# Who issues which load, store and preload in the stage before attention, in a pre-norm layer kernel on eight cores

### What does this kernel compute?

```python
def layer(x):
    z = layernorm(x)
    q, k, v = z @ Wq.T, z @ Wk.T, z @ Wv.T          # 16 heads of 64
    q = q * cos - roll(q, 1, axis=-1) * sin          # k alike
    a = softmax(q @ k.T / 8) @ v
    x = x + a @ Wo.T
    # w -> round(w / mean|w|) clipped to -1..1, times mean|w|
    # rows -> 8 bits by their largest value
    h = gelu(bitlinear(layernorm(x), w1, b1))        # 1024 -> 4096
    return x + bitlinear(h, w2, b2)                  # 4096 -> 1024
```

### What was edited?

- In the first stage x from row tile 8 on and w1 are loaded from ScalarE's program instead of SyncE's; w1 comes in 32 pieces of 512 KB in four buffers, and its sums are spread over row blocks 1 to 6.
- SyncE issues the first stage's stores alone: the V stores of a row block go between the K and Q stores of the next one, three after each unit (all eight at once in the last block).
- The weights of V arrive in two halves by columns; the tables of cosines in three pieces; the small constant matrices in another order, with separate semaphores. In the last row block all K units come before the V units, and the bound for the exponent is computed amid the V units.
- K, Q and V of attention's first block are loaded before the barrier by GpSimd (the last four key tiles of V by SyncE), so SyncE starts attention with blocks 1 and 2.
- Wo is converted to bf16 in scratch by GpSimd's queue at weight chunk 64 of attention instead of at row tile 8 of the first stage.
- VectorE waits for the two biases at its first use of them, not at the start of attention.

```diff
+        Kp = [mk(st_all, f"Kp{i}", [128, S], BF16) for i in range(2)]
+        Qp = [mk(st_all, f"Qp{i}", [128, 512], BF16) for i in range(2)]
+        Vp = [mk(st_all, "Vp0", [128, NKT, 128], BF16)]
+        DK = [SM["dK0"], SM["dK1"]]
+        DV = [SM["dV0"], SM["dV1"]]
...
-        w1a = [mk(st_A, f"w1a{i}", [128, 2048]) for i in range(2)]
-        junk = mk(st_A, "junk", [128, 2048], BF16)
+        w1a = [mk(st_A, f"w1a{i}", [128, 1024]) for i in range(4)]
...
+        def v_unit(v):
+
+            tb, r = divmod(v, 8)
+            if tb in (0, NTB - 1):
+                return tb, r % 4, r // 4
+            return tb, r // 2, r % 2
+
+        def kv_pair(e, b, sem):
+            qb, m = divmod(b, NP)
+            e.dma_start(out=Kp[b % 2][:],
+                        in_=kscr[2 * m:2 * m + 2].rearrange(
+                            "h a f s -> (h a f) s")).then_inc(sem, 16)
+            e.dma_start(out=Qp[b % 2][:],
+                        in_=qscr[2 * m:2 * m + 2, :, :,
+                                 qb * 512:(qb + 1) * 512].rearrange(
+                            "h a f s -> (h a f) s")).then_inc(sem, 16)
+
         @block.sync
         def _(e):
+            def load_rot(lo, hi, sem):
+                e.dma_start(out=cos_s[:, lo:hi], in_=cosT[:, lo:hi]
+                            ).then_inc(sem, 16)
+                e.dma_start(out=sin_s[:, lo:hi], in_=sinT[:, lo:hi]
+                            ).then_inc(sem, 16)
+
+            def store_kq(n):
+                tb, kind, i = KQ[n]
+                scr = kscr if kind == "k" else qscr
+                e.wait_ge(SM["vKR"], n + 1)
+                for part in range(2):
+                    e.dma_start(
+                        out=scr[4 * i:4 * i + 4, part, :,
+                                tb * 512:(tb + 1) * 512],
+                        in_=kcs[n % 6][:, part, :],
+                    ).then_inc(KSEM[n % 6], 16)
+
+            def store_v(tb, m, sem):
+                e.dma_start(out=vscr[m, :, 4 * tb:4 * tb + 4, :],
+                            in_=vst[tb % 2][:, m, :, :]).then_inc(sem, 16)
+
             e.dma_start(out=eye_f[:], in_=eyef).then_inc(SM["dEYF"], 16)
             for i in range(4):
                 e.dma_start(out=xs[i][:], in_=x_tm[i * 128:(i + 1) * 128, :]
                             ).then_inc(XSEM[i], 16)
-            e.dma_start(out=cos_s[:, 0:512], in_=cosT[:, 0:512]
-                        ).then_inc(SM["dCS"], 16)
-            e.dma_start(out=sin_s[:, 0:512], in_=sinT[:, 0:512]
-                        ).then_inc(SM["dCS"], 16)
+            load_rot(0, 512, SM["dCS0"])
             e.wait_ge(SM["dWk"], 32)
             for i in range(4, 8):
                 e.dma_start(out=xs[i][:], in_=x_tm[i * 128:(i + 1) * 128, :]
                             ).then_inc(XSEM[i], 16)
-            e.wait_ge(SM["dWq"], 32)
-            e.dma_start(out=cos_s[:, 512:S], in_=cosT[:, 512:S]
-                        ).then_inc(SM["dCS"], 16)
-            e.dma_start(out=sin_s[:, 512:S], in_=sinT[:, 512:S]
-                        ).then_inc(SM["dCS"], 16)
...
+            for n in range(4):
+                store_kq(n)
+            e.wait_ge(SM["dWv0"], 16)
+            load_rot(512, 2048, SM["dCS1"])
+            for n in range(4, 8):
+                store_kq(n)
+            e.wait_ge(SM["dWv1"], 16)
+            load_rot(2048, S, SM["dCS2"])
+            for tb in range(1, NTB):
+                units = [n for n in range(NKQ) if KQ[n][0] == tb]
+                slots = 4 if tb < NTB - 1 else 1
+                per = len(units) // slots
+                for i in range(slots):
+                    for n in units[per * i:per * (i + 1)]:
+                        store_kq(n)
+                    if i == 0:
+                        e.wait_ge(SM["aVE"], 8 * tb)
+                    for m in range(NP)[3 * i:3 * i + 3] if slots > 1 else range(NP):
+                        store_v(tb - 1, m, VSEM[(tb - 1) % 2])
+            e.wait_ge(SM["aVE"], 8 * NTB - 4)
+            store_v(NTB - 1, 0, SM["dVS7"])
+            for m in range(1, 4):
+                store_v(NTB - 1, m, VSEM[1])
+            e.wait_ge(SM["dVS7"], 16)
+            e.dma_start(out=Vp[0][:, NKT - 4:NKT, :],
+                        in_=vscr[0, :, NKT - 4:NKT, :]
+                        ).then_inc(SM["dV7"], 16)
+            e.wait_ge(SM["aVE"], 8 * NTB)
+            for m in range(4, NP):
+                store_v(NTB - 1, m, VSEM[1])
+            e.wait_ge(VSEM[1], 16 * (NP * 3 + NP - 1))

         @block.gpsimd
         def _(e):
...
                         in_=src[hf * 512:(hf + 1) * 512, :].rearrange(
                             "(c p) f -> p c f", p=128)).then_inc(sem, 16)

-            e.dma_start(out=eye_b[:], in_=eyef).then_inc(SM["dEYE"], 16)
+            e.dma_start(out=eye_b[:], in_=eyef).then_inc(SM["dEYB"], 16)
+            load_w(wkE, wk_b, SM["dWk"])
+            e.dma_start(out=hb_b[:], in_=hblk).then_inc(SM["dHB"], 16)
+            load_w(wqE, wq_b, SM["dWq"])
+            for hf in range(2):
+                e.dma_start(
+                    out=wv_b[:, :, hf * 512:(hf + 1) * 512],
+                    in_=wvT[:, hf * 512:(hf + 1) * 512].rearrange(
+                        "(c p) f -> p c f", p=128)
+                ).then_inc(SM["dWv0" if hf == 0 else "dWv1"], 16)
             e.dma_start(out=eye_h[:], in_=eyef).then_inc(SM["dEYE"], 16)
-            e.dma_start(out=hb_b[:], in_=hblk).then_inc(SM["dEYE"], 16)
-            load_w(wkE, wk_b, SM["dWk"])
-            load_w(wqE, wq_b, SM["dWq"])
-            load_w(wvT, wv_b, SM["dWv"])
             for t in range(4, NKT):
                 e.wait_ge(SM["aR"], t + 1)
                 if t >= 2:
...
                                 mv[t % 4][:, 0:1], rs[t % 4][:, 0:1],
                                 ALU.subtract, ALU.mult
                                 ).then_inc(SM["gZ"], 1)
-                if t == 8:
-                    e.dma_start(out=woscr, in_=woT).then_inc(SM["dWOS"], 16)
-            e.wait_ge(SM["dWOS"], 16)
+            for i in range(6):
+                e.wait_ge(KSEM[i], 32 * len(range(i, NKQ, 6)))
+            kv_pair(e, 0, SM["dP0"])
+            e.wait_ge(VSEM[0], 16 * NP * 4)
+            e.wait_ge(VSEM[1], 16 * NP * 3)
+            e.dma_start(out=Vp[0][:, 0:NKT - 4, :],
+                        in_=vscr[0, :, 0:NKT - 4, :]).then_inc(SM["dP1"], 16)

         @block.vector
         def _(e):
...
                 elif n == 8:
-                    e.wait_ge(SM["dCS"], 64)
+                    e.wait_ge(SM["dCS1"], 32)
+                elif tb == 4:
+                    e.wait_ge(SM["dCS2"], 32)
...
+            def load_x(t):
+                if t >= NKT:
+                    return
+                if t < 12:
+                    e.wait_ge(SM["vZ"], t - 7)
+                else:
+                    e.wait_ge(SM["gZ"], t - 11)
+                e.dma_start(out=xs[t % 8][:],
+                            in_=x_tm[t * 128:(t + 1) * 128, :]
+                            ).then_inc(XSEM[t % 8], 16)
+
+            def load_w1(ch):
+                if ch >= 32:
+                    return
+                if ch >= 4:
+                    e.wait_ge(SM["aW1"], ch - 3)
+                e.dma_start(
+                    out=w1a[ch % 4][:],
+                    in_=w1T[(ch // 4) * 128:(ch // 4 + 1) * 128,
+                            (ch % 4) * 1024:(ch % 4 + 1) * 1024],
+                ).then_inc(ASEM[ch % 4], 16)
+
             def w1abs(ch):
-                e.wait_ge(SM["dA0" if ch % 2 == 0 else "dA1"],
-                          16 * (ch // 2 + 1))
-                e.activation(junk[:], w1a[ch % 2][:], AF.Abs,
+                e.wait_ge(ASEM[ch % 4], 16 * (ch // 4 + 1))
+                e.activation(w1a[ch % 4][:], w1a[ch % 4][:], AF.Abs,
                              accum_out=w1sum[:, ch:ch + 1]
                              ).then_inc(SM["aW1"], 1)

...
                 rstd(t)
             for t in range(4):
                 evac_z(t)
-            rstd(4)
             for n in range(8):
                 square(n)
                 if n % 2 == 1:
-                    rstd(5 + n // 2)
+                    rstd(4 + n // 2)
+                    load_x(8 + n // 2)
             for i in range(4):
                 evac_v(2 * i)
                 evac_z(4 + i)
+                load_x(12 + i)
                 evac_v(2 * i + 1)
-                if i % 2 == 1:
-                    w1abs(i // 2)
-            n = 8
-            for tb in range(1, NTB):
+                if i == 1:
+                    rstd(8)
+            for ch in range(4):
+                load_w1(ch)
+            n, ch, fresh = 8, 0, 0
+            for tb in range(1, NTB - 1):
                 for i in range(4):
                     square(n)
                     n += 1
+                    for c in range(fresh, ch):
+                        load_w1(c + 4)
+                    fresh = ch
                     evac_v(8 * tb + 2 * i)
```

(102 more changed lines are left out.)

### Where does the old version spend its time?

One profiled execution on the slowest core, in us unless ns is written; L12 is line 12 of the kernel. 1 busy time (PEld: TensorE's weight loads), 2 busy tenths in 40 slices (PEclk: granted clock), 3 DMA queues, 4 the chain that ended last, 5 costly groups with the idle time before them and its releaser, 6 DMA issues.

```text
span 1957.9 us, 35025 instructions; the slowest of 8 cores (1940.6 to 1957.9 us)
## 1 busy us (share of the span) xinstructions
PE 1606.0 (82%) x12306; PEld 599.9 (31%) x12346; DVE 1028.3 (53%) x1429; ACT 1347.6 (69%) x1420; POOL 221.4 (11%) x186
## 2 busy tenths in 40 slices
PE   4578878658878887988989888988897998967787
PEld 1233334112222222333323233333332333323443
DVE  4245534268999655455345535445555455266542
ACT  2334355769989878877797877878877878852432
POOL 2233342111211000000000000000000000000000
PEclk9788989889989999999999989999998999989898
DMA  9666655886777411111141111113311111020000
GB/s 212 199 165 191 214 182 173 261 271 220 240 268 222 176 67 47 47 58 57 47 144 47 57 47 57 47 58 109 127 47 57 47 58 58 1 98 4 19 11 22
DMA packets 70070, 216.86 MB, mean 111 GB/s; under 512 B 6480, under 2 KB 33232, under 8 KB 59216
## 3 DMA queue, kind: packets, MB, share of 16 engines
q1 hardware_dynamic: 47792, 141.11, 21.4%
q0 software_dynamic: 22112, 73.51, 12.8%
HBM read 191.63 MB, written 31.46 MB: 114 GB/s over the span
## 4 chain that ended last, share of the span: by engine, by line
PE 47%; DVE 14%; DMA 9%; ACT 8%; SPq 7%; DVEq 6%; issue 6%; POOL 1%; ACTq 1%; another core or an unknown queue 0%; POOLq 0%
PE PS L849 12%; PE PS L883 9%; PE PS L786 8%; PE PS L769 8%; ACT Et L974 7%; SPq L275 4%; PE PS L796 3%; DVEq L1038 2%; DMA w1a<-w1T 2%; PE PS L820 2%; DMA h<-w2T 2%; PE PS L546 2%; DVE wgt L1039 2%; DVE hm L1108 2%; DVE q2s L1104 2%
## 5 line engine op out<-in xcount | busy, mean ns | idle before, releaser
L974 ACT ACTIVATE Et<-PS,negG 128x1024 bf16<-128x1024 f32 x1024 | 1064.4, 1134 | 232.7 <-PE PS L772 201.2
L769 PE MATMUL PS<-Qp,Kp 64*128 64x512 bf16 x1024 | 364.4, 387 | 135.2 <-ACT Et L974 117.0
L772 PE MATMUL PS<-Qp,Kp 64*128 64x512 bf16 x1024 | 372.0, 394 | 0.0
L786 PE MATMUL PS<-Et,Vp 128*32 128x512 bf16 x4096 | 324.9, 401 | 28.9 <-DVEq L1002 27.2
L849 PE MATMUL PS<-w1q,q1f 128*128 128x512 fp8e4 x1024 | 254.6, 387 | 28.1 <-DVE q1f L1154 28.1
L1160 DVE SCALAR_TENSOR_TENSOR h<-PS,c1o,b1b 128x512 f32<-128x512 f32 x128 | 95.7, 748 | 292.0 <-PE PS L849 291.1
L883 PE MATMUL PS<-w2q,q2f 128*128 128x512 fp8e4 x1024 | 240.8, 384 | 1.9 <-ACT q2f L989 1.6
L769 PEld LDWEIGHTS PS<-Qp,Kp 64*128 64x128 bf16 x1024 | 90.3, 93 | 444.6 <-issue 433.7
L796 PE MATMUL PS<-Et,ones_b 128*32 128x512 bf16 x2048 | 202.4, 396 | 0.0
L546 PE MATMUL PS<-wv_b,zT 128*128 128x512 bf16 x498 | 126.6, 396 | 33.1 <-ACT vst L455 18.4
L849 PEld LDWEIGHTS PS<-w1q,q1f 128*128 128x128 bf16 x1024 | 88.4, 99 | 179.0 <-issue 98.1
(11 more groups left out here) (126 smaller groups left out, 1552.9 us busy)
## 6 DMA issues: line engine op xcount, KB each, us to landing
Kp<-kscr SPq DMA_DIRECT2D x32, 1024.0 KB, 4.8
h<-w2T POOLq DMA_DIRECT2D x64, 512.0 KB, 5.3
Vp<-vscr SPq DMA_DIRECT2D x32, 1024.0 KB, 5.5
xs<-x_tm SPq DMA_DIRECT2D x32, 512.0 KB, 10.4
w1a<-w1T SPq DMA_DIRECT2D x16, 1024.0 KB, 14.8
h<-w1T POOLq DMA_DIRECT2D x32, 512.0 KB, 5.4
kscr<-kcs SPq DMA_DIRECT2D x64, 128.0 KB
vscr<-vst SPq DMA_DIRECT2D x64, 128.0 KB, 2.8
```

Of the source, the lines that this page charges most:

```text
L769: e.matmul(Sp[it % 2][:, 0:512], K[0:64, j * 128:(j + 1) * 128], Q[0:64, :], start=True, stop=True, tile_position=(0, 0), skip_group_check ...
L772: e.matmul(Sp[it % 2][:, 512:1024], K[64:128, j * 128:(j + 1) * 128], Q[64:128, :], start=True, stop=True, tile_position=(64, 0), skip_gro ...
L786: e.matmul(cV[32 * r:32 * r + 32, :], Vp[b % 2][:, j, 32 * r:32 * r + 32], E[:, 512 * (r // 2):512 * (r // 2) + 512], start=(j == 0), stop ...
L974: e.activation(Et[it % NE][:], Sp[it % 2], AF.Exp, bias=negG[:, m:m + 1], scale=SCALE).then_inc(SM["aEX"], 1)
```

### How fast was the old version?

| what | value |
|---|---|
| time, median of 3 runs | 1965.3 us (1960.11 to 2081.88) |
| profiled execution: its own time, span of the slowest core | 1959.47 us, 1957.9 us |
| PE busy over the span | 1606.0 us (82%) |
| ACT, DVE, POOL busy | 1347.6 us (69%), 1028.3 us (53%), 221.4 us (11%) |
| PE busy in 0-100, 100-200, 200-300, 300-343 us | 49.4, 77.7, 77.6, 36.4 us |
| ACT busy in the same stretches | 27.4, 40.7, 47.2, 22.2 us |
| DMA share and rate in the same stretches | 0.82, 0.68, 0.61, 0.52; 201, 187, 194, 168 GB/s |
| granted TensorE clock in the same stretches | 0.86, 0.90, 0.91, 0.97 |
| DMA share and rate at 220-240 us | 0.69, 207 GB/s |
| ACT and DVE busy in 400-500, 500-600 us | 87.9 and 76.8, 92.5 and 92.2 us |

### Faster or slower?

Run time went down by 1.2%.

The change makes the kernel faster by 24 us: the ratio of the times is 0.9878, with a 95% interval of 0.9834 to 0.9922. The median is 1937.97 us (1930.81 to 1941.62) against 1960.11 us (1957.62 to 1965.30) before. Slow executions, some per cent longer and as a rule with a lower granted clock on one die, are left out of the medians and ratios here; one of the kernel before took 2081.88 us, and with it the median before is 1962.7 us. The profiled execution of the changed kernel took 1939.82 us; its cores span 1910.5 to 1937.7 us.

What follows compares the result with a forecast made beforehand. The prediction took the stage before attention as bound by what arrives late, most visibly w1 loads queued behind stores, not by TensorE. Sum: 1960 - 30 - 10 - 12 + 4 = 1912 us, range 1890 to 1940.

Steps and rivals of the forecast that it cites:

- the border to attention: Start of attention: first K and Q loaded before the barrier, last V stores ahead of the wait; some 10 us go.
- the first block: Attention's first block: VectorE no longer waits for bias loads, so its evacuation should not stall TensorE 14.5 us; 12 counted.
- I count 30 us: Stage before attention: w1 loads no longer wait for stores, V weights and cosines shorten the start; 30 us gained.
- may give back 4 us: First attention rows: Wo conversion moves onto the queue feeding VectorE's weight chunks; may cost 4 us.
- a ScalarE too full of issues and sums: First stage: ScalarE becomes the limit, w1 gain lost plus some 15 us; Wo stalls chunks 30; about 1970 us; slower 0.03.

### Why the forecast went half way

The forecast was 48 us of gain, 1912 us; measured were 24 us, 1938 us. The direction was right and the waits it named were real. The sum was twice too large, and its largest term came out as a number by luck. By the medians of the cores the terms, forecast and then measured, are 30 and 29.7 us for the first stage, 10 and 6.5 us for the border to attention, 12 and 16 us for the first block, and 4 and 19 us given back for Wo.

- **Main cause of the gain: x and w1 loads that no longer stand behind stores in SyncE's program.** Done alone in the kernel before, this part took the time from 1963.7 to 1945.9 us, with ScalarE's waits for w1 down from 53.6 us to none on the slowest core. In the whole change the bias wait adds to it: moved alone, it gave 8 to 10 us (ratio 0.995), through TensorE's stall at the end of the first block, 14.5 us before and 2.8 us with it. That term was forecast at 12 us; its mechanism was right and its size a little high.
- **The step that failed first: "I count 30 us"** for the first stage, out of 41 us of w1 waits on the chain and 14 us for V weights. The loads alone end the last projection at 316.0 instead of 329.9 us, 13.9 us earlier. With everything changed but Wo converted in the first stage, as before, it ends at 324.0 us, only 5.9 us earlier. The waits were real, but TensorE was not held by all of them: with the loads moved alone, ScalarE's waits for w1 fell from 47.9 to 1.4 us, TensorE's waits for ScalarE only from 51.3 to 41.8 us, and VectorE's waits for stores to free its six buffers of K and Q grew from 23.9 to 50.0 us (medians of the cores). A chain names one wait at a time; here the length of its links was far more than their removal gave.
- **That the 30 us came out all the same is luck.** The other 23.8 of the 29.7 us came from a part that the prediction did not count there, Wo leaving the first stage (324.0 to 300.2 us). Late stores and w1 loads went with it: with Wo there, VectorE waits 42.0 us for stores and ScalarE 16.2 us for w1, without it 19.9 us and not at all.
- **The term that lost most: the Wo conversion "may give back 4 us".** It gave back 19: between blocks 4 and 5 of attention the kernel needs 54.4 us instead of 35. One transfer of 29.1 us stands on GpSimd's queue ahead of the w2 chunks, and the four buffers of lead do not cover it: VectorE waits 16.0 us, TensorE 22.6 us. In eight pieces, same bytes and same stretch, the longest such wait on the slowest core is 3.1 us and the kernel takes 1926.4 us. The Trainium skill, "DMA: Bandwidth & Descriptors", section "SWDGE vs HWDGE vs iDMA", says that a transfer that changes its type can only be issued from GpSimd; the traces agree as far as they go, since the conversion and the chunks pass on the software queue, 82.0% of the 16 engines from 495 to 530 us. Gain and loss of the move cancel: with Wo in either place the kernel takes 1937 to 1938 us.
- **What the prediction did not see: spreading the V stores makes a wait.** With two buffers, the V copies of a row block need the stores of the block two before; spread between K and Q stores, the last of them land too late, and ScalarE waits 33.4 us, where it had no such wait before. With the V stores issued together again that wait is 8.4 us and the kernel takes 1929.1 us. The median core starts attention only 4 us earlier, since VectorE's waits for K and Q stores grow from 19.9 to 44.3 us instead.
- **The border, forecast at 10 us, gave 6.5.** From the last projection to the first scores it takes 7.7 instead of 14.2 us. The wait for the first Q is gone, but the last V stores still have to land first, 5.8 us on the chain.
- **The range (1890 to 1940 us) held the time,** near its upper end; the outcome, within 2%, had been given 0.25. The opposite way that was named, a ScalarE too full of issues and sums, did not come: an issue of w1 took it 0.34 us in the median, and TensorE waited less for ScalarE than before (35.2 instead of 51.3 us in the median of the cores).

The Trainium skill, "DMA: Bandwidth & Descriptors", section "Issuing engines are not separate DMA queues", says that starting transfers from several engines only saves the time of issuing them. Here the move gave 18 us, though an issue of w1 takes 0.34 us: what was saved is the time that an issue spent in a program behind waits for other engines' results. That the 16 engines are shared, as the section says, agrees with the longer waits for stores, 23.9 to 50.0 us, when the loads came earlier.

What stays open: the shares of the halved V weights, the smaller w1 pieces and the new order of the last row block were not taken apart. Together with the spread of the V stores they cost the first stage 8 us beside the loads (last projection at 324.0 us with them, 316.0 without). No run moved Wo alone or with the loads alone, so the 23.8 us of its leaving hold with the other parts in place. Pieces of Wo and V stores at once were not tried together.

### What carries over to other kernels?

Before pricing a wait on the chain, look for the waits just behind it on the other engines: here, buffers that come free by a store's landing were the next limit. When a transfer is moved, price both places, the one it leaves and the one it enters; on a queue that feeds a paced consumer, cut it into pieces that the buffers' lead covers. Spreading stores makes room for others on the queue but lengthens the life of the buffers behind them; issuing them together delays the others. A third buffer for V might spare both, which no run tried. Check each term of a sum, and not only the sum: a term can come out right for another reason.

### What was not expected of the hardware?

The conversion of Wo between two tensors in device memory (4 MB of float32 read, 2 MB of bf16 written) cost about 20 us as one transfer in both places that were tried, 23.5 us in the first stage and 19 us in attention; in eight pieces it cost about 5 us. While it was in flight the DMA engines were full at 126 GB/s, against 0.91 at 287 GB/s without it. A likely reason shows in the queues from 70 to 110 us of the kernel with Wo in the first stage; the columns are packets, MB, and the packets' time as a share of 16 engines:

```profile
q0 software_dynamic: 80, 2.10, 45.3%
q10 hardware_dynamic: 1352, 4.91, 40.4%
...
w1a<-w1T ACTq DMA_DIRECT2D x5, 512.0 KB, 26.7
```

The conversion's 80 packets took the engines 3.6 us each (0.453 x 16 x 40 us / 80), 18 us per engine of the 24.8 us from its issue to its landing. The 1352 packets of ScalarE's loads took 0.19 us each, and the w1 loads, on another queue, landed 26.7 us after their issue, where the same stretch of the changed kernel shows 9.0 us. The Trainium skill, "DMA: Bandwidth & Descriptors", section "Queues, rings and completion order", says that an engine takes turns between queues packet by packet; by that, one such packet in turn with short ones takes most of the time, and these rows agree. A run that changes the packet length alone was not made, so this cause stays an argument.
